# Causal attention on one core: both heads of a row through one value product, rows in rising order, last layer's weights read from device memory

### What is the reference?

```python
def _L1_attn_ref(x, Wq, Wk, Wv, Wo):          # D = HS = 128, two query heads, one key and value head
    k = apply_rope(x @ Wk.T)
    v = x @ Wv.T
    q = apply_rope(jnp.einsum('btd,hkd->bhtk', x, Wq))
    scores = jnp.einsum('bhtk,bsk->bhts', q, k) * HS ** (-0.5)
    w = jax.nn.softmax(jnp.where(causal, scores, -jnp.inf), axis=-1)
    out = jnp.einsum('bhts,bsk->bhtk', w, v)
    return out.transpose(0, 2, 1, 3).reshape(B, T, 2 * HS) @ Wo.T

def _L1_ffn_ref(x, router_W, router_b, ln_g, ln_b, W1, b1, W2, b2):   # 8 experts, the best two of each row
    w, idx = jax.lax.top_k(x @ router_W + router_b, 2)
    ...
    a = jax.nn.gelu(jnp.einsum('bseh,ehf->bsef', h, W1) + b1, approximate=False)
    y = jnp.einsum('bsef,efh->bseh', a, W2) + b2 + x[:, :, None, :]
    return jnp.einsum('bseh,bse->bsh', y, gates)
```

### What was edited?

For each row both heads are handled together: the exponentials of two tiles and two heads are transposed into one bank and copied at once, and a value tile is the stationary operand of one product of 256 columns (two heads of 128 queries). The result is already transposed, so ScalarE copies it as it is, each head is projected by itself, and the two projections are scaled by their reciprocals and added afterwards. Rows go from 0 to 15; the scores of the next row are spread over the steps of this one. The exponentials have one buffer for each of two rows. The work of the router is placed at other rows, and more of the rows are sent late. The weights of the mixture are no longer brought to SBUF ahead; each item's are read from device memory into one of five slots.

```diff
-SEND_FIRST, SEND_SECOND = 5, 18
+SENDS = (14, 17)
...
-        p = m.sb("p", [P, 2, SEQ])
+        p0 = m.sb("p", [P, HC, SEQ])
+        p = [p0, room[:, at[1]:at[1] + HC * SEQ].rearrange("p (h k) -> p h k", h=HC)]
...
-        rows = [qt for k in range(KT // 2) for qt in (k, KT - 1 - k)]
-        units = [(qt, h) for qt in rows for h in range(HC)]
+        pairs = [(r + 2) // 2 for r in range(KT)]
+        SHARED = False
...
+        def pair_of(r, s):
+            return min(2, r + 1 - 2 * s)
+
+        def ahead(r, s):
+            if r + 1 == KT:
+                return []
+            todo = [(h, c) for h in range(HC) for c in range(chunks[r + 1])]
+            quota = -(-len(todo) // max(1, pairs[r] - 1))
+            return todo[s * quota:(s + 1) * quota]
...
-                sp.wait_ge(v_mm, BATCH * BB)
-                sp.wait_ge(rope_lo, BATCH * NR)
-                W.weights(sp, dr)
...
-                    nc.vector.tensor_scalar(o[:, w, :], pv[:, 0:D], rden[:, w:w + 1], None, ALU.mult).then_inc(o_ready, 1)
...
                     dve.wait_ge(out_mm, b * KT + r + 1)
-                    nc.vector.tensor_copy(acc[:, s, :], misc[:, 2 * P:3 * P]).then_inc(y_copied, 1)
+                    nc.vector.tensor_scalar(acc[:, s, :], misc[:, 0:P], rden[:, w, 0:1], None, ALU.mult).then_inc(y_scaled, 1)
+                    dve.wait_ge(y_scaled, b * KT + r + 1)
+                    nc.vector.scalar_tensor_tensor(acc[:, s, :], misc[:, P:2 * P], rden[:, w, 1:2], acc[:, s, :], ALU.mult,
+                                                   ALU.add).then_inc(y_copied, 1)
...
+                    for r in range(KT):                      # VectorE
+                        for s in range(pairs[r]):
+                            K = firstp[r] + s
...
+                                wd = pair_of(r, s) * HC * P
+                                nc.vector.tensor_copy(pt[:, K % 2, 0:wd], tb[:, K % 2, 0:wd]).then_inc(pt_copied, 1)
+                            if b == BACK:
+                                between(r, s)
+                            maxima(b, r + 1, ahead(r, s))
+                            if s == min(1, pairs[r] - 1):
+                                denominators(b, r)
+                                if r > 0:
+                                    row_out(b, r)
...
+                def outputs(b, r):                           # ScalarE
+                    act.wait_ge(pv_mm, b * NP + firstp[r + 1])
+                    if r > 0:
+                        act.wait_ge(out_mm, b * KT + r)
+                    nc.scalar.activation(ot[:, :], pv[:, 0:HC * P], ACT.Copy).then_inc(ot_copied, 1)
...
+                    for a in range(pair_of(r, s)):           # transposes
+                        t = 2 * s + a
+                        for h in range(HC):
+                            last = nc.tensor.transpose(tb[:, K % 2, (a * HC + h) * P:(a * HC + h + 1) * P],
+                                                       p[r % 2][:, h, t * P:(t + 1) * P], ident[:, :])
...
-                    for a in range(nt):                      # values
-                        last = nc.tensor.matmul(pv[:, 0:D], pt[:, k % 2, a * P:(a + 1) * P], v[:, c * BPT + a, :],
-                                                start=(c == 0 and a == 0), stop=(c == chunks[u] - 1 and a == nt - 1))
+                    if s == 0 and r > 0:
+                        pe.wait_ge(ot_copied, b * KT + r)
+                    for a in range(pair_of(r, s)):
+                        t = 2 * s + a
+                        last = nc.tensor.matmul(pv[:, 0:HC * P], v[:, t, :], pt[:, K % 2, a * HC * P:(a + 1) * HC * P],
+                                                start=(t == 0), stop=(t == r))
...
-                    for h in range(HC):
-                        last = nc.tensor.transpose(misc[:, h * P:(h + 1) * P], o[:, h, :], ident[:, :])
...
                     for h in range(HC):
-                        last = nc.tensor.matmul(misc[:, 2 * P:3 * P], ot[:, h * P:(h + 1) * P], wo[:, h, :],
-                                                start=(h == 0), stop=(h == HC - 1))
+                        last = nc.tensor.matmul(misc[:, h * P:(h + 1) * P], ot[:, h * P:(h + 1) * P], wo[:, h, :],
+                                                start=True, stop=True)
...
+                        for s in range(pairs[r] + 1):        # TensorE
+                            if s < pairs[r]:
+                                transposes(b, r, s)
+                                for h, c in ahead(r, s):
+                                    scores(b, r + 1, h, c)
+                            if s > 0:
+                                values(b, r, s - 1)
...
-ORDER = list(range(BT)) + [BT + qt for qt in BACK_ROWS]
+ORDER = list(range(TILES))
...
-WRING = 4
+WRING = 5
...
-LOGITS_AT = FRONT_AT + 2 * len(TURNS) + 1
-COUNT_AT = LOGITS_AT + 3
+LOGITS_AT = FRONT_AT + len(TURNS)
+COUNT_AT = LOGITS_AT + 1
...
-                    sp.dma_start(wslot[:, j % WRING, None, :], wt[:, bass.ds(expert, 1), :]).then_inc(ws_in[j % WRING], 16)
+                    sp.dma_start(wslot[:, j % WRING, None, :], dr["d_weights"][:, bass.ds(expert, 1), :]).then_inc(ws_in[j % WRING], 16)
...
-                F.send(nc, pool, dr, 0, range(SEND_SECOND, SIZES[0]))
+                F.send(nc, pool, dr, 0, range(SENDS[1], SIZES[0]))
```

More of the change, by code:

```diff
@@ L1891, in causal_attention, with tiles_of, by_act, copied_before @@
         pt_copied = m.sem("pt_copied")
+        pt_shared = m.sem("pt_shared")
         pv_mm = m.sem("pv_mm")
         den_step = m.sem("den_step")
-        o_ready = m.sem("o_ready")
-        ot_mm = m.sem("ot_mm")
         ot_copied = m.sem("ot_copied")
         out_mm = m.sem("out_mm")
+        y_scaled = m.sem("y_scaled")
         y_copied = m.sem("y_copied")
-        rows = [qt for k in range(KT // 2) for qt in (k, KT - 1 - k)]
-        units = [(qt, h) for qt in rows for h in range(HC)]
[L1903 to L1906, removed]
+        chunks = [(r + BPT) // BPT for r in range(KT)]
+        first = [HC * sum(chunks[:r]) for r in range(KT + 1)]
+        NC = first[KT]
+        pairs = [(r + 2) // 2 for r in range(KT)]
+        firstp = [sum(pairs[:r]) for r in range(KT + 1)]
+        NP = firstp[KT]
+        SHARED = False
         R = 1 + HC
         NR = BB * R
[L1910 to L1917, removed]
+        def tiles_of(r, c):
+            return min(BPT, r + 1 - c * BPT)
+        def pair_of(r, s):
[6 more added lines that the diff above has]
+            return todo[s * quota:(s + 1) * quota]
+        def by_act(K):
+            return SHARED and K % 3 == 2
+        def copied_before(K):
+            return sum(1 for k in range(K) if not by_act(k)), sum(1 for k in range(K) if by_act(k))
         def vbank(i):
@@ L1938, in _, with between @@
             def _(dve):
-                def front(u):
-                    if u == 0:
+                def between(r, s):
+                    if r == 1 and s == 0:
                         LF.scales(nc, dve, 0)
                         LF.numbers(nc, dve, 0)
-                    if u == 11:
+                    if r == 6 and s == 0:
                         LF.row_stats(nc, dve, 2)
+                    if r == 6 and s == 1:
                         LF.variances(nc, dve, 2)
-                    if u == 12:
+                    if r == 7 and s == 1:
@@ L1947, in front @@
                         LF.scales(nc, dve, 1)
[L1948 to L1956, removed]
+                    if r == FRONT_AT + SECOND_LOGITS + 1 and s == 0:
                         dve.wait_ge(LF.copied, SECOND_LOGITS + 1)
@@ L1974, in between @@
+                    if r == LOGITS_AT + 1:
+                        if s < 4:
+                            LF.find(nc, dve, 7 + 4 * s, min(11 + 4 * s, SIZES[0]))
+                        if s == 3:
                             LF.experts(nc, dve, 0)
[L1975 removed]
+                        if s == 4:
                             LF.marks(nc, dve, 0)
[L1977 removed]
+                        if s == 5:
                             LF.both_marks(nc, dve, 0)
[L1979 to L1980 removed]
+                    if r == LOGITS_AT + 2:
+                        if s == 0:
@@ L1991, in between @@
                             LF.rows_of(nc, dve, 0)
-                        if c == 1:
+                        if s == 4:
                             LF.chosen_rows(nc, dve, 0)
-                        if c == 2:
+                        if s == 5:
                             LF.positions(nc, dve, 0)
+                        if s == 6:
+                            LF.gates(nc, dve, 0)
+                    if r == KT - 1 and s == 2:
+                        LF.row_stats(nc, dve, 3)
+                    if r == KT - 1 and s == 3:
+                        LF.variances(nc, dve, 3)
@@ L2061, in output, with chunk_max @@
[L2061 to L2069, removed]
-                    nc.vector.tensor_scalar(o[:, w, :], pv[:, 0:D], rden[:, w:w + 1], None, ALU.mult).then_inc(o_ready, 1)
```

(197 more changed lines are left out.)

135 lines of the change are left out of this document (50 added, 85 removed).

### What does the profiler show before the change?

One profiled execution on the slowest core, in us unless ns is written; L12 is line 12 of the kernel. 1 busy time (PEld: TensorE's weight loads), 2 busy tenths in 40 slices (PEclk: granted clock), 3 DMA queues, 4 the chain that ended last, 5 costly groups with the idle time before them and its releaser, 6 DMA issues. The chain is left out here.

```text
span 2232.4 us, 39063 instructions
## 1 busy us (share of the span) xinstructions
PE 1793.9 (80%) x14540; PEld 1366.6 (61%) x14540; DVE 1502.7 (67%) x3563; ACT 979.3 (44%) x2151; POOL 906.1 (41%) x622
## 2 busy tenths in 40 slices
PE   3888888887389999899997599759897788366993
PEld 2677776776356665456655476537785677354883
DVE  5777877876577774677764688786777678262234
ACT  2455555455225556245554354322332442123664
POOL 3555555654314556055553255440002200615444
PEclk9999999999669999599998799889998899676997
DMA  5111211121100000000000123195000200113563
GB/s 170 65 60 67 77 63 63 67 77 39 39 1 1 2 1 2 0 1 1 2 1 1 55 96 97 57 228 134 1 1 1 77 1 1 44 47 113 201 221 124
DMA packets 81595, 128.43 MB, mean 58 GB/s; under 512 B 12896, under 2 KB 44512, under 8 KB 80896
## 3 DMA queue, kind: packets, MB, share of 16 engines
q1 hardware_dynamic: 76864, 116.54, 16.1%
q0 software_dynamic: 4544, 9.41, 1.3%
HBM read 42.81 MB, written 28.94 MB: 32 GB/s over the span
## 5 line engine op out<-in xcount | busy, mean ns | idle before, releaser
L1047 POOL TENSOR_TENSOR mb_psum<-mb_pt 128x1024 f32<-128x1024 f32 x112 | 267.0, 2386 | 317.2 <-ACT mb_pt L1027 316.5
L1027 ACT ACTIVATE mb_pt<-mb_stb 128x1024 f32<-128x1024 f32 x256 | 249.1, 1021 | 150.3 <-PE mb_stb L1128 149.8
L915 DVE TENSOR_REDUCE mb_mxp<-mb_p1b 128x1 f32<-128x512 f32 x352 | 231.1, 683 | 69.5 <-PE mb_p1b L1112 65.9
L351 DVE TENSOR_TENSOR ma_tr<-ma_pbank,ma_cs 128x512 f32<-128x512 f32 x256 | 161.5, 683 | 92.1 <-PE ma_pbank L66 83.3
L2292 PE MATMUL mc_pv<-mc_v,mc_pt 128*128 128x128 f32 x1088 | 152.1, 284 | 44.0 <-DVE mc_pt L2111 42.9
L2210 ACT ACTIVATE mc_p<-mc_sb,mc_nb 128x512 f32<-128x512 f32 (+3 forms) x160 | 98.0, 621 | 202.6 <-DVE mc_nb L2058 182.5
L2292 PEld LDWEIGHTS mc_pv<-mc_v,mc_pt 128*128 128x128 f32 x1088 | 135.4, 194 | 56.9 <-DVE mc_pt L2111 53.1
L488 ACT ACTIVATE ma_e<-ma_sbank,ma_mx 128x80 f32<-128x80 f32 x512 | 120.4, 385 | 98.6 <-DVE ma_mx L358 98.6
L1112 PE MATMUL mb_p1b<-mb_ks,mb_qs 96*128 96x512 f32 x352 | 154.0, 483 | 6.5 <-DVE mb_qs L908 3.2
L439 POOL TENSOR_TENSOR ma_qt<-ma_tr,ma_swp 128x512 f32<-128x512 f32 x64 | 82.4, 1289 | 168.6 <-DMA ma_swp<-ma_tr 168.3
L1128 PE MATMUL mb_stb<-mb_qs,mb_ks 98*128 98x512 f32 x512 | 145.0, 405 | 0.8 <-ACT mb_pt L1027 0.8
(11 more groups left out here) (404 smaller groups left out, 4749.8 us busy)
## 6 DMA issues: line engine op xcount, KB each, us to landing
ma_swp<-ma_tr SPq DMA_DIRECT2D x256, 128.0 KB, 2.0
md_wslot<-mw_room SPq DMA_DIRECT2D x39, 516.0 KB
d_xs<-mw_blank SPq DMA_DIRECT2D x1, 16899.0 KB, 71.1
mb_gb<-b_gates SPq DMA_DIRECT2D x64, 256.0 KB, 3.2
md_xs<-d_xs SPq DMA_DIRECT2D x39, 131.0 KB
mw_room<-d_w SPq DMA_DIRECT2D x2, 2048.0 KB, 11.0
md_work<-d_ret SPq DMA_DIRECT2D x8, 512.0 KB, 5.8
mg_X<-x SPq DMA_DIRECT2D x4, 512.0 KB, 9.6
```

Source lines behind the costliest of these rows:

```text
L351: nc.vector.tensor_tensor(tr[:, G % TRS, part, :, :], pbank[:, i % 2, :].rearrange("p (c t) -> p c t", c=2), cs[:, b // 2, part, None, :]. ...
L915: nc.vector.tensor_reduce(mxp[:, r // NCH, r % NCH:r % NCH + 1], pass_bank(r), AXX, ALU.max).then_inc(p1_max, 1)
L1027: nc.scalar.activation(pt[:, T % RING, :, :].rearrange("p (b h) q -> p b (h q)", b=2), stb[:, 2 * (i % 2):2 * (i % 2) + 2, :], ACT.Exp, sc ...
L1047: nc.gpsimd.tensor_tensor(psum[:, n % SUMS, :, :], pt[:, T % RING, :, :], pt[:, (T + 1) % RING, :, :], ALU.add).then_inc(summed, 1)
```

### How long did it take before?

| what | value |
| --- | --- |
| time, median of 3 runs | 2233.57 us (2231.2 to 2234.99) |
| the profiled execution: time, span | 2234.26 us, 2232.4 us |
| mean granted TensorE clock | 0.909 |
| busy: TensorE, VectorE, ScalarE, GpSimd | 1793.9, 1502.7, 979.3, 906.1 us |
| first to last product with the values | 1508.4 to 1980.9 us, between them the load of the second batch |
| first copy of an expert's weights to a slot | 2000.99 us |

### What was predicted before the run?

The prediction took TensorE to set the pace in the causal attention. Its sum was 2233.6 - 20 (wide products) - 13 (transposes and scaling) + 10 (short rows and router) = about 2210 us, range 2186 to 2238.

### What happened to the run time?

Run time went down by 1.8%.

| what | before | after |
| --- | --- | --- |
| time, median of 4 runs | 2232.86 us (2231.2 to 2234.99) | 2192.65 us (2191.89 to 2193.34) |
| ratio, 95% interval | | 0.9817 (0.9805 to 0.9829) |
| span of the profiled execution | 2232.4 us | 2191.5 us |
| attention, first batch | 192.2 us | 175.3 us |
| load of the second batch | 44.7 us | 44.6 us |

The gain lies in the two batches: 16.9 and 23.9 us. The start of the first batch came 2.1 us later in the profiled execution after, and the part behind the attention was 2.1 us shorter.

What follows compares the result with a forecast made beforehand.

Steps and rivals of the forecast that it cites:

- TensorE sets the pace, and its idle time is mostly the hand-over to VectorE and back: Causal attention, both batches: TensorE, busy 168.21 of 191 and 192.77 of 258 us, bounds; idle time mostly exchange with VectorE.
- Products of 256 columns save 20 us: Attention's value products: two heads cost about 0.44 us a tile instead of 0.52, some 20 us less over 272 tile pairs.
- The transposes (13 us of TensorE) and VectorE's scaling (22 us, less 13) go: Attention result: 64 transposes (about 13 us) and VectorE's scaling (22 us) go against scaled read, fused add; some 13 us more.
- One hand-over of the accumulator instead of two: End of each attention row: the single accumulator bank is handed over once, by ScalarE; no separate size given.
- Rising order and the denser router work cost 10 us: Both attention batches: four shortest rows together expose their chains, router work falls between short rows; 10 us lost.
- The strongest way to the other side, 2243 us by short rows and router work: Attention: short rows and router expose chains on VectorE, hand-over gains vanish; about 2243 us, chance of slower 0.17.
- Weights from device memory count for nothing: Last layer: weights read through one slot more count nothing; one more late tile costs about what the moved power saves.

### Why was the prediction right in its range and wrong in its sum?

The prediction was 2210 us, 23 us less than before, in a range of 2186 to 2238; measured were 2192.65 us, 40 us less. Direction and range fit, but by luck: the largest gain of the sum is not there, and the main cause stands in it only as a loss. The main cause of the 40 us is not the new way of the result: with the old one put back alone, 36 of the 40 us stayed (2196.95 us). As far as the runs show it, it is the new schedule: a whole row with both heads is now the unit of work, in rising order, with the next row's scores spread over its steps. This is shown for the first batch, which has no router and no loading of weights in it. With order and products the same, going from one head to a whole row as the unit took this batch from 192.1 to 178.3 us with the old way of the result, and from 194.4 to 176.6 us with the new one. In the second batch the same schedule comes together with the router's new places, the moved stores of its rows and the weights that are no longer loaded, and how its 23.9 us divide among them stays open.

- *TensorE sets the pace, and its idle time is mostly the hand-over to VectorE and back.* The first half held; the second only in part. Of the 24.6 us of idle time in the first batch before, 11.5 were waits for ScalarE's exponentials (ScalarE in turn waited 91.7 us for the bias from VectorE), 5.9 for the end of the load and 5.8 for VectorE's copies; in the second, 26.7 of 63.9 us were two waits beside the stores of the router's rows. Idle time in both batches fell from 88.4 to 65.2 us, busy time by 17.6 us.
- *Products of 256 columns save 20 us.* This step failed. It divided the length of a group of ten records, which holds the time that the last record needs to finish, by five (0.26 us a product), and set it against the distance from start to start of wide products (0.44 us). A group of two wide records takes 0.59 us though the next group starts 0.44 us after it, and four records of 128 columns take 0.61 us where eight take 1.06 (first batch in rising order in the kernel before): 0.11 us for each further record, or about 0.45 us for two heads' products, as much as the wide one. Groups alike give 1.06 us for eight records of 128 columns and 1.03 us for four of 256, and the value products of the first batch kept TensorE busy for 74.8 us before and 72.2 after. With every wide product split in two the kernel took 2192.77 us, 0.1 us more. The Trainium skill (TensorE: Matmul & The Clock Gate, Step-by-step: what each phase is for) states that the rate is set by the columns alone; the groups of eight and of four agree.
- *The transposes (13 us of TensorE) and VectorE's scaling (22 us, less 13) go.* They went, but they are worth little: with the old way of the result put back alone the kernel took 4 us more, with overlapping intervals. The new way in the old unit-by-unit schedule gave nothing: 2236.14 us, against 2230.16 us for the same schedule and order of the first batch with the old way. (The ratios to before are 1.0011 and 0.9996; in the first of the two a lower granted clock in the first batch, 0.94 instead of 0.96, took back a part of the time of the transposes.) That TensorE's share is high did not make every microsecond taken from it count.
- *One hand-over of the accumulator instead of two.* In the old unit-by-unit schedule the new way, without a scaling by VectorE at the end of each unit, did not shorten the waits there: TensorE waited 14.1 us for copies in the first batch, against 10.8 us with the scaling.
- *Rising order and the denser router work cost 10 us.* This failed in sign, and it looked at half of the change. Rising order alone, in the kernel before, changed nothing (first batch 192.1 against 192.2 us). Put back to the old order in the kernel after, the first batch took 193.9 us instead of 175.3, and the whole 2207.30 us. Order and row-wise lookahead belong together: next to a long row a short one has no steps to spread the long one's scores over, and TensorE waited 9.0 us for a bank to form them in.
- *The strongest way to the other side, 2243 us by short rows and router work.* It did not come. The second batch gained 23.9 us, more than the first, and TensorE's waits for the bank that the router shares with the result fell there from 13.3 to 0.8 us. 9.7 us of the gain are less idle time beside the router's stores, of which 28 instead of 36 now go out in a row. What the moved stores, the router's new places, the load of 4 MB of weights that is gone, and the schedule are each worth was not tried apart; one and the same code of the second batch took 247.4 and 241.5 us in two executions, so some us of it are scatter.
- *Weights from device memory count for nothing.* The part behind the attention was 2.1 us shorter, with a slot more and one more tile sent late; these were not tried apart, and the old code of this part took from 243.4 to 247.5 us in three executions, so the 2.1 us cannot be told from scatter.

### What carries over to other kernels?

On an engine that is busy for 74 to 87% of a stage, as here, first list its waits by where they stand in the loop: a longer loop body was worth 13.8 and 17.8 us of one batch's 192, the removed scaling and transposes no more than 2. Make the loop body longer, so that each wait and each finishing step has other work of the same stage beside it, and let the order of bodies of different length follow from that lookahead. And compare groups of the same make: the length of a group holds the end of its last record, a distance from start to start does not.

### What did the runs show of the hardware?

While GpSimd issues indirect stores of the router's rows (one each 1.26 us), and some us beyond, other engines stand still for long stretches. In the second batch of the kernel after, VectorE is idle for 4.75, 9.85 and 11.21 us before three of its copies, although the profile shows no local work that they wait for ("remote"), and TensorE loses 24.1 us in three waits (6.63, 7.61 and 9.83):

```profile
1884.13 0.69 DVE L2116 COPY mc_pt<-mc_tb 128x512 f32<-128x512 f32 x1 [4.75 <-remote]
1884.88 2.08 PE L2313 MATMUL mc_pv<-mc_pt,mc_v 128*128 128x256 f32 x4 [6.63 <-issue]
...
1893.95 0.96 POOL L2729 DMA_INDIRECT d_xs<-mw_xr,mw_posu  x1 [0.30 <-issue]
1894.68 0.69 DVE L2116 COPY mc_pt<-mc_tb 128x512 f32<-128x512 f32 x1 [9.85 <-remote]
...
1906.58 0.69 DVE L2116 COPY mc_pt<-mc_tb 128x512 f32<-128x512 f32 x1 [11.21 <-remote]
1907.33 2.07 PE L2313 MATMUL mc_pv<-mc_pt,mc_v 128*128 128x256 f32 x4 [9.83 <-DVE mc_pt L2116]
```

Behind each of these waits the same group of four products takes 2.07 or 2.08 us instead of 1.03: windows over the three groups show a granted clock of 0.50, the lower level of 1.2 GHz, and one over the group of 1.03 us shows 1.00.

It is not VectorE alone: in the kernel before ScalarE has a wait of 12.3 us put down to "remote" in the same stretch, and one of 20.1 us for which the profile shows no releaser (engine, line, what for: us in total, times, longest):

```profile
ACT mc_p L2210 <- issue: 20.1, 1, 20.1
...
ACT mc_ot L2219 <- remote: 12.3, 1, 12.3
```

The lost time goes with the number of stores in a row: from the first store to 6 us behind the last, TensorE is idle for 28.8, 33.9 and 35.2 us in the three kernels that send 36, and for 22.8 to 26.0 us in the five that send 28. All of the first kind work unit by unit and all of the second row by row, so the two are not separated. Whether the stores cause the waits was not tried; the traces only show them side by side.
